# Moving the gathers of an image rotation between the ticks of an attention

## The diff under test

From slot 11 to 68 two gathers are issued per slot, and a third in every even slot up to 64; slot 69 issues none. The slots 66, 67 and 68 issue two each, where there were four (five in slot 68, four in slot 69), and each waits first for an attention product (`o_ready`) of tick u - 5. Ahead of the image stage 143 gathers are issued instead of 141: 137 instead of 124 up to slot 65, then 6 instead of 17.

```diff
-                if u >= FIRST_GATHER:
-                    for n in range(2 + (u % GROUPS == 0) + 2 * (u >= TICKS + 2)):
+                if TICKS + 2 <= u < C_SLOTS - 1:
+                    pool.wait_ge(a.o_ready, u - C_ATTEND)
+                if FIRST_GATHER <= u < C_SLOTS - 1:
+                    for n in range(2 + (u % 2 == 0 and u < TICKS + 2)):
                         pool_gather(pool, done)
                         done += 1
```

## What the kernel has to compute

```python
x = x + attn(cond(x, subject), W_key, W_query, W_values, W_output, ...)   # 16 sequences x 128 x 128, 16 heads of 64
x = x + ffn(rigid(x, offset, angle), ...)                                  # six layers of local attention and feed-forward
x = x + gla(lap(x), ...)
x = x + moe(types(x, type_idx), ...)

def rigid(X, dx, angle):        # each 128 x 128 sequence is an image, rotated and shifted
    ix, iy = turned_and_shifted_grid(dx, angle)
    ix0, iy0 = floor(ix), floor(iy)
    return (gather(iy0, ix0) * (wy0 * wx0) + gather(iy0, ix0 + 1) * (wy0 * wx1)
            + gather(iy0 + 1, ix0) * (wy1 * wx0) + gather(iy0 + 1, ix0 + 1) * (wy1 * wx1))
```

## Baseline

| | before |
|---|---|
| median of three runs | 2589.62 us |
| profiled execution | 2590.31 us |
| its span | 2588.5 us |
| first attention, its steady part | 15.65 us per block of four ticks |
| last output product of the attention starts | 284.78 us |
| first product of the image stage starts | 289.00 us |
| slopes of images 2 and 3 on GpSimd | 308.50 to 310.92 us |
| VectorE's three adds beside those slopes | 2.49 us; the three of the step after, 0.95 us |
| busy, of the whole span | PE 93%, VectorE 78%, ScalarE 73%, GpSimd 68% |

### Its profile

How to read it: one execution, slowest core, us unless ns; L and a number is a source line. 1 busy time by engine, 2 the same in 40 slices (tenths; PEclk the granted TensorE clock), 3 DMA queues, 4 the chain that set the end, 5 groups by cost and what they waited for, 6 DMA issues and landing times.

```text
span 2588.5 us, 98068 instructions
## 1 busy us (share of the span) xinstructions
PE 2410.3 (93%) x36441; PEld 1708.6 (66%) x36441; DVE 2006.6 (78%) x4387; ACT 1889.3 (73%) x6630; POOL 1764.6 (68%) x1605
## 2 busy tenths in 40 slices
PE   6999778879999999999999999999999999789999
PEld 5888544446666666666666666666666666368874
DVE  5555699978888888888888888888888888555544
ACT  4777788858888888887888888888887788433323
POOL 1888886468888887778887887888877887212200
PEclk9999999999999999999999999999999999899999
DMA  4111210021112111111112111211111111100000
GB/s 120 15 15 15 50 13 12 10 78 34 33 35 63 39 37 33 51 45 41 33 33 66 41 32 35 62 36 40 33 52 45 40 33 33 32 1 1 1 1 17
DMA packets 176292, 91.06 MB, mean 35 GB/s; under 512 B 40926, under 2 KB 172232, under 8 KB 175824
## 3 DMA queue, kind: packets, MB, share of 16 engines
q1 hardware_dynamic: 167200, 80.50, 11.5%
q0 software_dynamic: 8192, 4.21, 1.5%
q10 hardware_dynamic: 432, 0.07, 0.0%
HBM read 30.57 MB, written 3.76 MB: 13 GB/s over the span
## 4 chain that ended last, share of the span: by engine, by line
PE 37%; DMA 25%; SPq 21%; DVE 10%; issue 5%; POOL 2%; ACT 1%; DVEq 0%; POOLq 0%; ACTq 0%
DMA rg_prod<-vt 23%; SPq L556 20%; PE bank L1114 3%; DVE rg_prod L952 3%; PE bank L626 2%; PE bank L1131 2%; PE scores L1166 2%; PE bank L1177 2%; PE bank L1121 2%; PE scores L654 2%; PE scores L1148 1%; PE bank L1847 1%; PE bank L1871 1%; PE bank L667 1%; DVE t_pair L933 1%
## 5 line engine op out<-in xcount | busy, mean ns | idle before, releaser
L1549 POOL TENSOR_TENSOR rs<-ssc,neg_half 128x8 f32<-128x8 f32 x384 | 640.7, 1669 | 44.6 <-DVE ssc L1370 44.6
L1539 POOL TENSOR_TENSOR t_pair<-qn_pair,tabs 128x512 f32<-128x512 f32 x384 | 488.8, 1273 | 10.7 <-DVE qn_pair L1358 9.8
L1477 ACT ACTIVATE pr<-scores,negmax 128x64 f32<-128x64 f32 x1536 | 461.7, 313 | 46.9 <-DVE negmax L1378 19.8
L1529 POOL TENSOR_TENSOR pr<-pr,rec 128x256 f32<-128x256 f32 x384 | 235.2, 612 | 307.4 <-DVE rec L1350 307.1
L1114 PE MATMUL bank<-wqk,xs 128*128 128x512 f32 x768 | 402.8, 607 | 15.2 <-DVE qn_pair L1358 11.5
L1013 POOL DMA_INDIRECT rg_win<-rg_images,share_down x256 | 258.6, 1010 | 89.5 <-issue 57.6
L1477 ACT ACTIVATION_READ_ACCUMULATOR pr<-scores,negmax 128x1 f32 x1536 | 311.5, 203 | 0.0
L1468 ACT COPY vt<-bank 128x256 f32<-128x256 f32 x361 | 135.1, 374 | 210.3 <-PE scores L1166 120.3
L1366 DVE TENSOR_REDUCE ss<-sq 128x8 f32<-128x512 f32 x384 | 261.3, 680 | 34.5 <-ACT sq L1500 32.9
L1358 DVE TENSOR_TENSOR qn_pair<-bank,rs 128x512 f32<-128x512 f32 x384 | 258.0, 672 | 20.1 <-POOL rs L1549 19.9
L1378 DVE TENSOR_REDUCE negmax<-scores 128x4 f32<-128x256 f32 x384 | 163.0, 424 | 135.3 <-PE scores L1166 127.4
(11 more groups left out here) (307 smaller groups left out, 5495.0 us busy)
## 6 DMA issues: line engine op xcount, KB each, us to landing
rg_prod<-vt SPq DMA_DIRECT2D x1536, 32.0 KB
wqk<-in_L_ffn_Wqkv SPq DMA_DIRECT2D x20, 256.0 KB
rg_win<-rg_images,share_down POOLq DMA_INDIRECT x256
wv<-in_L_ffn_Wqkv SPq DMA_DIRECT2D x20, 128.0 KB
wo<-in_L_ffn_Wo SPq DMA_DIRECT2D x20, 128.0 KB
w<-in_L_ffn_W SPq DMA_DIRECT2D x6, 341.0 KB
rg_images<-rg_prod SPq DMA_DIRECT2D x1, 1625.0 KB, 10.0
rg_images<-XT SPq DMA_DIRECT2D x16, 64.0 KB, 1.5
```

The lines of the kernel that those rows point to most:

```text
L1477: ex = act.activation(pr[t % 2][:, h * BAND:(h + 1) * BAND], sl_ps[:, h // 2, h % 2 * BAND:(h % 2 + 1) * BAND], ACT.Exp, bias=negmax[t % 2 ...
L1539: pool.tensor_tensor(t2[t % 2][:, :].rearrange("p (i h f e) -> p i h f e", i=2, h=GH, f=2), qn[t % 2][:, :].rearrange("p (i h f e) -> p i ...
L1549: pool.tensor_tensor(rs[t % 2][:, :], ssc[t % 2][:, :], neg_half[:, 0:8], ALU.pow)\
```

## A guess before measuring

The prediction took GpSimd to replace TensorE as the limit of the first attention, with VectorE bounding the image stage. +12 us for the attention and -4 us for the image stage gave +8 us, 2597.6 us, between 2592 and 2602 us.

## Timing with the edit

New time over old: 1.005, so close to no change.

| | before | after |
|---|---|---|
| median | 2589.84 us (10 runs, 2584.07 to 2595.41) | 2602.44 us (9 runs, 2598.11 to 2607.54) |
| span of the profiled execution | 2588.5 us | 2603.6 us |
| block of four ticks in the first attention | 15.65 us | 16.61 us |
| first to last sum of the attention (`XT` at L738) | 58.1 to 288.6: 230.5 us | 58.7 to 302.1: 243.4 us |
| from there to the first `rs` of the local attention | 242.7 us | 240.6 us |

The kernel became slower: the ratio is 1.005, with a 95% interval from 1.0036 to 1.0065, which is 9.3 to 16.8 us. The two profiled stages that the change reaches give 12.9 us of loss and 2.1 us of gain.

The account below looks back on a forecast made before the run.

Parts of the forecast that it names:

- That GpSimd would become the limit, at 16.6 us a block: First attention: one added gather makes a GpSimd block of four ticks 16.6 us, longer than TensorE's 15.65 us.
- Plus 12 us for the attention: First attention: thirteen blocks with one added gather each, at 0.9 us a block, taken as +12 us.
- 0.5 us less in the first: First attention block: the margin between a scaling and its transpose takes some 0.5 us off the loss.
- 1.25 us for the last gather: End of the first attention: TensorE already waits for GpSimd there, so the last added gather costs its full 1.25 us.
- Minus 4 us for the image stage: Image stage, VectorE's: GpSimd no longer enters some 14 us late; 4.5 us back at most, less a slopes collision: -4 us.
- The term for the first 31 of its 64 steps: Image stage: with GpSimd caught up before the fifth step, 31 x 0.14 = 4.5 us come back at most.
- the collision of the slopes of images 2 and 3: Early image stage: these slopes still collide after the change, costing about 0.5 to 1 us.
- The way to the other side, a pipeline that hides half of the gathers: Attention loses only 6 us, image stage returns 4.5 and earlier slopes 1.5: about 2589.6 us; within 0.3% had chance 0.42.
- The fewer gathers of the last slots: Last slots: 6 gathers instead of 17, so GpSimd no longer enters the image stage some 14 us late.

## Review

### Why the prediction was right in the mechanism of the attention and wrong in the size of the image stage

**The main cause.** The change made the kernel 12.6 us slower by the medians (2589.84 to 2602.44 us, ratio 1.005, interval 1.0036 to 1.0065) because GpSimd became the limit of the first attention. It works its queue in order, and each of 13 added gathers (0.94 us and 0.30 us of issue) stood ahead of a scaling of probabilities that TensorE waits for. A block of four ticks went from 15.65 to 16.61 us and the whole attention from 230.5 to 243.4 us. With the third gather put back to every fourth tick the attention took 230.6 us, and the kernel 1.0011 times the time before (0.9994 to 1.0029); with all gathers kept and only the scaling moved to VectorE it took 228.5 us; with a third gather in every tick it took 277.5 us, 1.22 us for each of the 28 further gathers. In the trace after the change every scaling starts only after the gathers ahead of it, as the one at 101.63 us right behind the added gather at 100.67 us. The Trainium skill, "PSUM — Partial Sum Buffer", section "Engine vs sequencer instructions", says that the queues of ScalarE, VectorE and GpSimd are strict FIFO; the trace agrees.

**That GpSimd would become the limit, at 16.6 us a block: right.** It was read from one row: in a block of 15.66 us GpSimd had waited 0.32 us, and a gather costs 1.25 us. The sum 15.66 - 0.32 + 1.25 = 16.6 us met the measured 16.61 us.

**Plus 12 us for the attention: 12.9 us were measured.** 11 full blocks took 0.96 us more each, which is 10.6 us; the first took 0.73 us more, the last 1.24 us, as forecast for the last gather, and the end behind it 0.3 us. The terms that I had named, 0.9 us for each of 12 blocks, 0.5 us less in the first and 1.25 us for the last gather, give 11.6 us. They were short by 0.7 us in the full blocks, by 0.3 us in the first, and by the 0.3 us of the end, for which there was no term; taking 12 us for 11.6 gave 0.4 us of this back by chance.

**Minus 4 us for the image stage: this is the step that failed; 2.1 us were measured** (242.74 to 240.60 us). The term for the first 31 of its 64 steps held: they took 112.05 us instead of 116.34 us, 4.3 us less against the 4.5 us at most that I had said, since GpSimd no longer ran behind and its slopes (two tables per image) no longer fell beside VectorE's adds. What I had priced too low is the collision of the slopes of images 2 and 3 with the first steps: I had said 0.5 to 1 us and then counted the smaller, and VectorE's first product came 1.4 us later after the attention's last sum (6.2 instead of 4.8 us). And a collision that I had not counted took 0.8 us: one step of 4.37 us instead of about 3.6, where a gather started late and the slopes behind it fell beside VectorE's adds. So 4.3 - 1.4 - 0.8 = 2.1 us. Beside those slopes three adds and the two instructions behind them, each with one tensor from SBUF as input, were stretched from 0.87, 0.56 and 0.69 us to 1.71, 0.86 and 0.92 us, while the products, which take one input from PSUM, kept their 1.28 us per pair in every step. The Trainium skill, "SBUF — State Buffer", section "SBUF: two separate sides", says that VectorE and GpSimd share a port pair as an exclusive lock that one instruction holds to its end, and that VectorE wants it in a two-port mode or with two inputs from SBUF. The trace fits this if the adds ran in a two-port mode, which no row shows.

**The range, 2592 to 2602 us: 0.4 us too low at its end.** The two stages gave 12.87 - 2.14 = 10.7 us where I had 8, and 1.9 us more by the medians lie outside them. They aren't explained: the stretch behind the image stage, in which no instruction was changed, took between 2056.3 and 2062.4 us in the six traces, with no order in it that follows the gathers, and the attention began 0.6 us later after the change. Single runs of the kernel before were up to 11 us apart in the first set, and its median was 2589.84 us in one set of runs and 2596.17 us in another. With a spread of that size a range had to reach more than 4 us above the forecast.

**The way to the other side, a pipeline that hides half of the gathers: it did not come.** Its depth absorbed 0.2 us once, in the first block (I had allowed 0.5 us), and nothing in the blocks behind it. GpSimd had 0.32 us of real waiting in a block to put 1.25 us into. That TensorE waited only 8.7 us in all for scalings between 60 and 285 us, and in pieces of at most 0.8 us, is the same loss seen from the other end, with the matmuls after each wait taking the rest.

**The fewer gathers of the last slots** were worth nothing in the loss. With them put back as they had been, beside a third gather in every second tick, the attention took 243.3 us and the kernel 1.0049 times the time of the kernel before.

### What to carry to other kernels

How much more an engine can take is not read from its busy share: GpSimd was busy 13.1 of 15.65 us in a block, but some 0.15 or 0.3 us of issue stood before each gather, and only 0.32 us of real waiting was left. Count the idle time that another engine ended, over one period of the loop, and set the added work against that; what went beyond it here came back in every period. What helped was to move the instruction that somebody waits for to an engine with room, at 2590.56 us against 2596.17 us for the kernel before. Another order of the gathers in the same queue was not tried; by the sum it has nothing to win where no waiting is left.

### What the runs showed of the hardware that I had not expected

- The scaling of 128x512 f32 took 1.04 us on GpSimd and 0.69 us on VectorE, and moving it, with all gathers kept, gave a kernel faster than the one before (ratio 0.9976, 0.9961 to 0.9991). What the move gives without the added gathers was not tried.
- In the image stage one gather of step 34 waited 2.70 us before it started, twice the 1.35 us of its neighbours, with "issue" as its releaser (time in which it waited for nothing that the profile shows), and put the slopes behind it onto VectorE's adds; the step took 4.37 us. The same step took 4.37 us with the third gather in every fourth tick and with the scaling on VectorE. It was the 210th gather each time. With a third gather in every tick the 210th waited 2.70 us too, at 411.13 us, but in a step without slopes, which took its usual 3.6 us. In the two kernels whose last slots are as before the change no gather waited so long. So the delay belongs to one place of the program, and it costs time only where slopes stand behind it; its cause stays open.

```profile
426.78 0.94 POOL L1013 DMA_INDIRECT rg_win<-rg_images,share_down  x1 [2.70 <-issue]
...
428.74 1.67 DVE L933 TENSOR_SCALAR qr_pair<-sq,share_down 128x256 f32<-128x256 f32 x3
428.99 0.63 POOL L1001 TENSOR_TENSOR pT<-share_down 128x256 f32<-128x256 f32 x1
```

- In the profiled execution after, TensorE's granted clock was 0.64 and 0.79 of full speed in the stretches 826 to 829 and 829 to 832 us, that is, at its lower level of 1.2 GHz for part of each; in the first of them it had been busy for 2.65 of 3 us, and in the 4 us ahead for 2.65 too. The kernel before showed 1.00 in the same two stretches of time, in which TensorE was busy throughout. This doesn't explain the spread of the stretch behind the image stage: the slowest of all, 2062.4 us with the third gather in every fourth tick, had a clock of 1.00 from 560 to 2000 us, and one of the fastest, 2056.9 us with the last slots put back, had 0.73 from 830 to 835 us and 0.72 from 1394 to 1400 us.
